# A wavelet and attention tower on eight cores: ten heads of lead for the row maxima, and the second image pair moved forward

**Profile.** The page is one execution under the profiler, slowest core; times in us unless marked ns, Lnnn a source line. Parts: engine busy times, 40 slices in busy tenths (PEclk is TensorE's granted clock), DMA queues, the critical chain, the costliest instruction groups (busy, mean ns, idle before and its releaser), DMA issues.

```text
span 173.0 us, 3127 instructions; the slowest of 8 cores (167.2 to 173.0 us)
## 1 busy us (share of the span) xinstructions
PE 131.4 (76%) x1120; PEld 86.4 (50%) x1120; DVE 102.9 (59%) x287; ACT 78.7 (45%) x174; POOL 27.5 (16%) x44
## 2 busy tenths in 40 slices
PE   0001998795899879067998987999997986999982
PEld 0001885673555535044555644656654554667871
DVE  1877998867427350262276667575646665316884
ACT  2000401343424894122555858556866745652180
POOL 5000004000000269542000002430000520100200
PEclk9999999999558999955799999999999999999999
DMA  4997040000000000500000000000000000000006
GB/s 140 250 277 273 0 97 24 0 0 5 1 0 1 4 3 0 101 21 5 0 1 2 5 5 0 1 1 4 1 3 4 1 5 1 0 0 4 0 2 242
DMA packets 4046, 6.40 MB, mean 37 GB/s; under 512 B 512, under 2 KB 2624, under 8 KB 3904
## 3 DMA queue, kind: packets, MB, share of 16 engines
q1 hardware_dynamic: 3488, 5.95, 12.0%
q10 hardware_dynamic: 544, 0.26, 0.7%
HBM read 4.05 MB, written 1.05 MB: 29 GB/s over the span
## 4 chain that ended last, share of the span: by engine, by line
PE 59%; DVE 13%; DMA 9%; issue 7%; ACT 6%; POOL 3%; SPq 1%; DVEq 0%; POOLq 0%
PE ps_s L974 19%; PE ps_o L1016 9%; DMA gw<-gate_w 6%; DVE negm L745 5%; PE ps_b L917 5%; DMA h<-img 4%; PE ps_m L955 2%; PE ps_c L938 2%; PE ps_a L910 2%; PE ps_m L1184 2%; ACT qx L411 2%; PE ps_a L923 2%; PE ps_c L917 2%; PE ps_a L931 2%; DVE prob L596 2%
## 5 line engine op out<-in xcount | busy, mean ns | idle before, releaser
L745 DVE TENSOR_REDUCE negm<-ps_m 128x2 f32<-128x512 f32 x60 | 38.7, 687 | 40.8 <-PE ps_m L955 38.5
L503 ACT ACTIVATE prob<-ps_s 128x512 f32<-128x512 f32 x60 | 32.5, 593 | 30.1 <-PE ps_s L974 29.2
L974 PE MATMUL ps_s<-qx,kx 32*128 32x256 f32 x240 | 37.9, 436 | 9.6 <-DVE negm L745 5.7
L955 PE MATMUL ps_m<-kp,qx 32*128 32x256 f32 x240 | 37.9, 437 | 1.1 <-ACT qx L411 1.1
L974 PEld LDWEIGHTS ps_s<-qx,kx 32*128 32x128 f32 x240 | 23.5, 203 | 19.0 <-issue 17.8
L955 PEld LDWEIGHTS ps_m<-kp,qx 32*128 32x128 f32 x240 | 22.7, 203 | 1.5 <-issue 1.0
L1016 PE MATMUL ps_o<-prob,vaug 128*32 128x256 f32 x256 | 18.0, 400 | 0.0
L917 PE MATMUL ps_b<-xnT,w_attn 128*128 128x256 f32 x44 | 13.9, 445 | 0.0
L1038 PE MATMUL ps_s<-w_attn,ident 128*128 128x256 f32 x40 | 11.7, 461 | 2.3 <-DVE gate L626 2.3
L1034 PE MATMUL ps_o<-gpart,blk 128*128 128x10 f32 x4 | 1.2, 368 | 14.4 <-DVE gpart L596 14.4
L1038 PEld LDWEIGHTS ps_s<-w_attn,ident 128*128 128x128 f32 x40 | 9.3, 239 | 4.1 <-issue 2.4
(11 more groups left out here) (168 smaller groups left out, 208.7 us busy)
## 6 DMA issues: line engine op xcount, KB each, us to landing
gw<-gate_w SPq DMA_DIRECT2D x1, 1152.0 KB, 9.9
img<-x SPq DMA_DIRECT2D x2, 512.0 KB, 7.5
out<-prob SPq DMA_DIRECT2D x4, 256.0 KB, 2.1
h<-img SPq DMA_DIRECT2D x6, 128.0 KB, 2.8
w_attn<-attn_w SPq DMA_DIRECT2D x1, 512.0 KB, 12.1
w_ffn<-ffn_w SPq DMA_DIRECT2D x1, 512.0 KB, 12.3
w_rows<-rows SPq DMA_DIRECT2D x1, 384.0 KB, 13.0
gw<-gate_w SPq DMA_DIRECT2D x1, 368.0 KB, 6.7
```

The source lines that it names most:

```text
L503: act.activation(flat(prob[:, h % 8]), score_bank(H * i + h)[:], ACT.Exp, scale=SCALE).then_inc(exp_ok, 1)
L745: dve.tensor_reduce(negm[:, i % 2, half, :, n % HC], scores, AX.X, ALU.max, negate=True).then_inc(max_ok, 1)
L955: done = pe.matmul(piece_bank(g)[:, c * T:(c + 1) * T], qx[rows, i, half, odd, c * P:(c + 1) * P], kp[rows, i, half], start=True, stop=True)
L974: done = pe.matmul(score_bank(n)[:, c * T:(c + 1) * T], kx[rows, i, half, odd, c * P:(c + 1) * P], qx[rows, i, half, odd], start=True, sto ...
```

**Old kernel.**

| what | before |
|---|---|
| device time, median of 3 (lowest, highest) | 174.79 us (174.59, 175.0) |
| profiled execution, its own time | 175.04 us |
| its span on core 3, the slowest | 173.0 us |
| spans of the cores 0 to 7 | 169.8, 169.4, 167.9, 173.0, 169.3, 167.2, 168.9, 171.5 us |
| mean granted TensorE clock, cores 0 to 7 | 0.969, 0.967, 0.979, 0.941, 0.967, 0.978, 0.970, 0.950 |
| busy on core 3: PE, DVE, ACT, POOL | 131.4, 102.9, 78.7, 27.5 us |

**Task.**

```
# tok: three Haar levels; bands gated per image
aw  = sigmoid(cur.reshape(B, -1) @ Wa + ba);  rec = cur * aw
for (h, v, d), (Wd, bd) in levels:            # coarse to fine
    w = softmax(flat(h, v, d) @ Wd + bd)
    rec = idwt2(rec, h * w[0], v * w[1], d * w[2])
# attention: 16 heads of 16 features; the keys are also the values
xn = layernorm(h);  k = v = xn @ Wk;  q = xn @ Wq
h = h + softmax((q * scale) @ (k * scale).T) @ v @ Wo + bo
# feed-forward with ternary weight
w_q = clip(round(weight / (mean|weight| + eps)), -1, 1)
xq  = clip(ln(h) * 128 / max|ln(h)|, -128 + eps, 128 - eps)
h   = h + (xq @ w_q) * (gamma * beta / 128)
```

**Change tried.** The lead of the pieces goes from 8 to 10 heads, and the pieces come in the order of the heads. In the ramp the last gate product, the gate sums and the gate logits of the second pair come before the slots, and the wait ahead of slot 0 is for 8 maxima. The three scalings of the second pair run after heads 3 and 5 in place of 5, 7 and 9. The variances of images 2 and 3 are taken after head 13 of slot 0 and head 1 of slot 1, in place of heads 11 and 13 of slot 0. Rows of maxima are transposed first in each gap, the next image's projections move to earlier gaps and other banks, and the previous image's tail to later ones. More dummy products are issued, at other places. Half of one feed-forward product moves behind the last slot.

```diff
-LEAD = 8
+LEAD = 10
...
-WARM_SLOT = {0: 1, 8: 1, 10: 2, 12: 1}
+WARM_RAMP = (1, 1, 4, 1)
+WARM_SLOT = {0: 2, 6: 3, 10: 3, 12: 1, 14: 3}
...
-        def pieced(g):
-            return (g // 2 ^ 1) * 2 + g % 2
-
         def piece_bank(g):
-            return [ps_m[0], ps_m[1], ps_c, ps_s[0]][g % 4] if g < LEAD else ps_m[g % 2]
+            return [ps_m[0], ps_m[1], ps_c, ps_s[0]][g % 4] if g < 8 else ps_m[g % 2]
...
                     if h == 1:
                         if t.has(-1):
                             evac_oT(i - 1, 3)
-                        if t.has(1) and t.has(-1):
-                            evac_xnT(i + 1, ps_c)
                         evac_values(i)
-                    if h == 3:
                         if t.s == 0:
                             gate_exp(1)
+                        if t.s == 1:
+                            evac_xnT(2, ps_c)
+                    if h == 3:
                         max_row(i, 2, ps_c)
-                    if h == 5:
-                        evac_oT(i, 0)
-                        if t.has(1):
-                            queries(i + 1, 0, ps_c)
                         if t.s == 0:
                             gate_scale(1, 2)
+                        if t.has(1):
+                            queries(i + 1, 0, ps_a)
+                    if h == 5:
+                        if t.s == 0:
+                            gate_scale(1, 1)
+                        evac_oT(i, 0)
+                        if t.s == 0:
+                            gate_scale(1, 0)
+                        if t.has(1) and t.has(-1):
+                            keys(i + 1, 0)
                     if h == 7:
                         max_row(i, 3, ps_c)
                         if t.s == 0:
-                            gate_scale(1, 1)
-                        if t.has(1):
                             keys(i + 1, 0)
-                    if h == 7 and not t.has(1):
-                        evac_attT(i - 1)
+                        if not t.has(1):
+                            evac_attT(i - 1)
                     if h == 9:
                         if t.has(1):
                             evac_oT(i, 1)
-                        if t.s == 0:
-                            gate_scale(1, 0)
-                        if t.has(1) and t.has(-1):
-                            evac_attT(i - 1)
+                            queries(i + 1, 1, ps_b)
                     if h == 11:
                         if not t.has(1):
                             evac_oT(i, 1)
-                        if t.has(-2):
-                            evac_zT(i - 2, ps_b if t.has(1) else ps_a)
-                        if t.has(1):
+                            evac_zT(i - 2, ps_a)
+                        else:
                             max_row(i + 1, 0, ps_c)
+                            if t.has(-1):
+                                evac_attT(i - 1)
+                            if t.has(-2):
+                                evac_zT(i - 2, ps_b)
                     if h == 13 and t.has(1):
                         evac_oT(i, 2)
                         keys(i + 1, 1)
...
                 for g in range(4):
                     piece(g)
                 plain(0, 1, ps_a)
+                gate_product(1, 2, last=True)
                 for g in range(4, LEAD):
                     piece(g)
-                gate_product(1, 2, last=True)
+                gate_logits(1)
...
-                n = pieced(g)
+                n = g
...
                         piece(H * i + h + LEAD)
                     if h == 1:
                         if t.s == 0:
-                            gate_logits(1)
+                            gate_values(1)
+                        if t.s == 1:
+                            variance1(3)
                         if t.has(-2):
                             normalised2(i - 2)
                     if h == 3:
                         if t.has(1):
                             plain(i + 1, 0, ps_b)
-                        if t.s == 0:
-                            gate_values(1)
-                        if t.has(-1):
-                            normalise(i - 1, 0, ps_a)
-                    if h == 5:
+                        else:
+                            normalise(i - 1, 0, ps_b)
                         if t.s == 0:
                             weight_size()
                         if t.s == 1:
                             ternary()
-                        if not t.has(1):
-                            normalise(i - 1, 1, ps_b)
-                    if h == 7 and t.has(1):
-                        if t.has(-1):
+                    if h == 5:
+                        if t.has(1):
+                            plain(i + 1, 1, ps_b)
+                        else:
                             normalise(i - 1, 1, ps_a)
-                        plain(i + 1, 1, ps_b)
+                        if t.has(-2):
+                            size2(i - 2)
+                        if t.s == 1:
+                            ternary_rounded()
+                    if h == 7 and t.has(1) and t.has(-1):
+                        normalise(i - 1, 0, ps_b)
                     if h == 9:
                         if t.s == 0:
                             weight_mean()
-                        if t.s == 1:
-                            ternary_rounded()
-                        if t.has(-2):
-                            size2(i - 2)
+                        if t.has(1) and t.has(-1):
+                            normalise(i - 1, 1, ps_a)
                     if h == 11:
-                        if t.s == 0:
-                            variance1(2)
                         if t.s == 1:
                             ternary_copies()
                     if h == 13:
                         if t.s == 0:
-                            variance1(3)
+                            variance1(2)
                         if t.s == 1:
                             normalised1(3)
...
             def burst(s, h):
@@ -988,7 +992,7 @@
                 n, g = H * s + h, H * s + h + LEAD
                 more = range(g, g + 2) if g < H * NI else ()
                 heads = range(n, n + 2)
-                if not more:
+                if n >= FOURS:
                     heads = range(n, n + 4 if h % 4 == 0 else n)
                     if n == FOURS:
...
                 gate_sums(0)
@@ -1054,22 +1058,24 @@
                 project(0, 0, 1, ps_b)
                 pe.wait_ge(xn_ok, 2)
                 transposes(ps_s[1], xn[:, 1]).then_inc(xnT_ps, 1)
-                first_pieces(0)
+                first_pieces(0, 4)
                 pe.wait_ge(glog_ok, 1)
-                wake(1, ps_o)
+                wake(WARM_RAMP[0], ps_o)
                 pe.wait_ge(kp_ok, 1)
                 project(0, 1, 0, ps_a)
                 pe.wait_ge(qx_ok, 1)
                 project(0, 1, 1, ps_b)
-                wake(1, ps_o)
+                wake(WARM_RAMP[1], ps_o)
                 pe.wait_ge(xnT_ok, 2)
                 maxima_rows(0, 0, ps_s[1])
-                first_pieces(4)
-                wake(1, ps_o)
+                first_pieces(4, 8)
+                wake(WARM_RAMP[2], ps_o)
+                gate_sums(1)
+                first_pieces(8, LEAD)
                 pe.wait_ge(mT_ok, 1)
+                wake(WARM_RAMP[3], ps_s[1], T)
                 maxima_rows(0, 1, ps_s[1])
-                wake(2, ps_o)
-                pe.wait_ge(max_ok, LEAD)
+                pe.wait_ge(max_ok, 8)
                 pe.wait_ge(mT_ok, 2)
 
             def slot(t):
@@ -1080,80 +1086,83 @@
                     if h == 0:
                         if t.has(-1):
                             values(i - 1, 3)
-                        else:
-                            gate_sums(1)
                         pe.wait_ge(kp_ok, halves_done(i, 1))
                         if t.has(-2):
                             pe.wait_ge(h2_ok, i - 1)
                         keys_by_token(i)
-                        if t.has(-1) and t.has(1):
-                            pe.wait_ge(mT_ok, quads_done(i, 1))
-                            pe.wait_ge(xn_ok, i + 2)
-                            transposes(ps_c, xn[:, (i + 1) % 2]).then_inc(xnT_ps, 1)
+                        if t.s == 1:
+                            pe.wait_ge(mT_ok, quads_done(1, 1))
+                            pe.wait_ge(xn_ok, 3)
+                            transposes(ps_c, xn[:, 0]).then_inc(xnT_ps, 1)
                     if h == 2:
+                        pe.wait_ge(mT_ok, quads_done(i, 1))
+                        if t.s == 1:
+                            pe.wait_ge(xnT_ok, 3)
+                        maxima_rows(i, 2, ps_c)
                         if t.has(1):
                             pe.wait_ge(xnT_ok, i + 2)
                             pe.wait_ge(qx_ok, halves_done(i, 1))
                             project(i + 1, 0, 0, ps_b)
-                        if t.has(-1):
                             pe.wait_ge(v_ok, i + 1)
```

(93 more changed lines are left out.)

**Estimate beforehand.** Bounds: PE, nearly always busy once the second pair is in, and a hole ahead of that. Terms: some minus 12 us on core 3, minus 9 on cores without the first dip; 163 us predicted, between 159.5 and 168.5.

**Outcome.** Faster: a run takes 11.1% less time than it did.

| what | before | after |
|---|---|---|
| device time, median of 4 (lowest, highest) | 174.69 us (173.14, 175.0) | 154.77 us (154.3, 155.36) |
| profiled execution, its own time | 175.04 us | 155.36 us |
| its span on core 3 | 173.0 us | 152.2 us |
| spans of the eight cores | 167.2 to 173.0 us | 151.3 to 152.2 us |
| mean granted clock of the cores | 0.941 to 0.979 | 0.995 to 1.000 |

The ratio is 0.8887, 95% interval 0.8819 to 0.8956. Times are medians over all executions, ratios leave out the executions in a second, slower state, in which some cores show a lower granted clock than the others. The kernel is 19.9 us faster, 4.7 us more than the range allowed.

A forecast was written before the change was run, and what follows sets the result against it.

The forecast's parts named there:

- The hole and the slow clock behind it: PE's 5.7 us wait: minus 5 us; some 8 us at half speed behind it: minus 3 to 4 us every core.
- When the rows would come: Image 2's token rows, before at 72.5 us: scalings about 5 us sooner, rows landing near 66 to 67 us.
- The lead of ten and the new order: PE's eight waits for maxima, 6.5 us, should mostly shrink with ten heads of lead and rows first; counted 3 us.
- The dummies: Nine more dummy products, each at half of 0.61 us, partly inside waits: a cost of 1 to 2 us.
- The first slow stretch: Core 3 at clock 0.50 from 45 to 50 us: ramp dummies aim there, about 3 us on cores with that dip.

**Why the prediction was wrong: half of the gain lay outside the hole.**

The kernel went from 174.69 to 154.77 us, and the forecast was 163 us with a floor of 159.5. The direction and the main mechanism were right; the sum was too small, and the term that made it so is the one for the longer lead and the new order.

**The hole and the slow clock behind it: right.** In the kernel before, DVE works in a fixed order and stood at the variance of image 2, the first image of the second pair, until its rows had been gated, synthesised and brought in. Its wait (core 3, 50 to 90 us):

```profile
DVE bn L722 <- DMA h<-img: 7.4, 1, 7.4
```

PE got no row maxima meanwhile, stood for 5.7 us (the hole) and then ran for some 10 us at 1.2 GHz. The forecast gave 5 us to the hole and 3 to 4 us to the clock, so 8 to 9. This is the largest single cause of the measured gain: with the second pair's scalings and variances put back late in the changed kernel, it took 162.87 us, 8.1 us more. With only the second pair's gating, scalings and variances moved in the kernel before, it took 164.62 us, 9.9 us less than 174.56; that also removed the first slow stretch, of which more below. The clock's share was measured by itself: with PE kept busy through the hole, which stayed, by dummy products (their result is never read), the kernel took 171.29 us, 3.7 us less than 175.0. That it would be 3 to 4 us on every core did not hold: cores that had only this slow stretch before spanned 167.2 to 169.8 us, and cores with none then 165.7 and 165.9, so 1.3 to 4.1 us. The Trainium skill, in "TensorE: Matmul & The Clock Gate", Part 1, says that throttled is the default state and activity releases it; the traces of these two kernels agree: 0.50 behind the idle hole, 1.00 in the same place once PE was busy. A run described in the last section does not, if activity is read as the profile's busy share.

**When the rows would come: right.** The last scaling was to come two bursts, about 5 us, sooner. On core 3 it ended at 54.3 us in place of 63.8, 9.5 us sooner, but 3.3 us of that were the first slow stretch, which delayed core 3 in the kernel before: on core 2, which did not have it, the last scaling had ended at 60.5 us. The rows were to land at 66 to 67 us; they were there when DVE came to the variance at 64.2 us.

**The lead of ten and the new order: the step that failed.** Each head's row maxima are taken from "pieces" that PE computes some heads ahead, now 10 in place of 8. The forecast took the eight waits for maxima of the kernel before, 6.5 us, said that they "should mostly shrink", and counted 3 us. Against the kernel with only the second pair moved, the changed kernel gained another 9.85 us. On core 3 that was 4.1 us in slot 0, 2.4 and 2.1 us in slots 1 and 2 and 1.6 us behind them, less a slot 0 that begins 2.3 us later; the rest is mainly the slow stretch between 50 and 60 us that the slowest cores of that kernel still had. It is not the dummies: with 15 of the 19 taken out the slots took the same 24.0, 23.8 and 23.4 us. The waits held only part of the term. Here is slot 1 before and after, the cuts being the transpositions of the keys:

```profile
84.27:110.31 26.04, 23.22 (x249) 14.35 (x245) 16.24 (x38) 16.76 (x36) 2.16 (x3) 1.00 0.01 2
69.24:93.04 23.80, 22.54 (x252) 14.78 (x249) 17.39 (x43) 16.96 (x38) 3.83 (x6) 1.00 0.01 2
```

From the start of slot 1 to the end, PE stood 11.1 us before and 7.7 us after, and it was busy for 77.6 and 75.3 us, with nearly as many instructions (772 and 762). So 3.4 of the 5.8 us gained there were idle time, in small pieces of several kinds: maxima, the queries' copies (1.2 us before, none after) and gaps of issue (1.4 us before, none after). The other 2.3 us were PE time that the same work no longer took, which no wait table shows; why was not isolated. To count half of one line of waits made the term less than half its size. The forecast also added its terms at their small ends: as stated they make 12 to 14 us for core 3, and it took 12.

The size of the lead was also tested. With a lead of 8 in the changed kernel, its pieces in the old order so that scores and pieces still run side by side, the time is 173.1 us, 18.3 us more. PE then waits 21.7 us in 14 waits for maxima on core 6, because the change asks for the rows of maxima first in each gap. So the new order does not pay without the lead: with 8 heads it gives slots 1 and 2 of 28.9 and 28.5 us, longer than the 26.0 and 25.5 of the kernel before, and with ten heads 23.8 and 23.4. How much the lead of ten would give with the old order in the gaps, and what the earlier projections give by themselves, was not tried; that split of the second half of the gain is open.

**The dummies: price misread, and no net cost.** Nine more dummies were to cost 1 to 2 us, at 0.3 us each. The row "x2" from which the price came is one dummy of two instructions, so 1.22 us at half speed; three in a row at full clock took 1.30 us, so 0.43 us a dummy. Yet they fill waits: with 15 of the 19 dummies in the later ramp and slot 0 taken out, slot 0 was no shorter on core 3 and the ramp 1.2 us shorter. The kernel took 155.52 us, 0.75 us more, since one core fell to 0.50 for 5 us and lost 2 us; the other seven spanned 151.0 to 151.7 us, against 151.3 to 152.2.

**The first slow stretch: gone, but not by the dummies alone.** Core 3's stretch at 0.50 from 45 to 50 us went away, and the spread of the cores fell from 5.8 to 0.9 us. The forecast gave about 3 us to it and credited the dummies in the ramp. With only the second pair moved, and no dummy more, no core was slow between 45 and 50 us either, though three were between 50 and 60 us; with few dummies in the changed kernel one core was slow at 45 to 50 us again. Which part removed it on which core was not isolated.

**What to carry to other kernels.**

Where one engine runs several streams in fixed order, look for the instruction in it that waits for a far producer: moving the producer's inputs up and the waiting instruction down was worth 8 to 10 us here, more than the 5.7 us wait that showed, as the clock fell behind it. A change that reorders a gap and one that lengthens the lead have to be priced together: each wait that the new order creates against each that the lead removes. Price the periodic slots by all their waits over all their repeats, small ones too, before halving anything, and do not take them for the whole: here the idle time was 3.4 of the 5.8 us gained behind slot 0.

**What the runs showed of the hardware that was not expected.**

Scores and pieces are products that use 32 rows of the array each, one of four strips. A burst has 16 such instructions. On four different strips they took 1.14 us (93.43 to 94.57 us, the changed kernel with a lead of 8 and the old order of pieces); on two strips that scores and pieces share, with the pieces in plain order, 2.0 us at full clock (45.75 to 47.75 us). The Trainium skill, "TensorEngine Tiling (Array Packing)", Key Properties, says that different tiles can execute weight loads and products in parallel; both traces agree. Between these two kernels, with the same lead, lie 65 us (238.0 and 173.1 us). The longer bursts alone explain some 24 us of it, an estimate of 0.86 us for each of 28 bursts with pieces; the clock fell as well, though PE was busy for 135.9 of the 155 us from 45 to 200 us on core 5. Window of core 5 of the slower one, PE busy 36.99 of 40 us at clock 0.50:

```profile
80.00:120.00 40.00, 36.99 (x167) 23.25 (x165) 11.07 (x27) 10.40 (x22) 2.16 (x3) 0.50 0.00 1
```

So a high busy share in the profile does not say that the granted clock stays at 2.4 GHz: here it stood at 1.2 GHz for 40 us. Some 22 us of PE's time in them were bursts on shared strips, the rest projections, values and transpositions, and PE stood for 3.0 us in two waits of up to 1.5 us. In the 20 us before it fell, PE had stood for 2.9 us in two such waits. Which property of that work let the clock fall was not isolated.
